# A frequency-mixing kernel: rows of a unit four partitions apart, all signals stored in the first stage, and X of unit 0 ahead of its fourteenth chunk

**Profile.** The page is one execution under the profiler, slowest core; times in us unless marked ns, Lnnn a source line. Parts: engine busy times, 40 slices in busy tenths (PEclk is TensorE's granted clock), DMA queues, the critical chain, the costliest instruction groups (busy, mean ns, idle before and its releaser), DMA issues.

```text
span 356.2 us, 9577 instructions; the slowest of 8 cores (345.9 to 356.2 us)
## 1 busy us (share of the span) xinstructions
PE 295.4 (83%) x4083; PEld 225.8 (63%) x4083; DVE 212.4 (60%) x339; ACT 180.2 (51%) x291; POOL 94.4 (26%) x83
## 2 busy tenths in 40 slices
PE   0969859969999889995999699888697989866593
PEld 0455359825944878784788588767474878522592
DVE  1867896988596766664467546664273676300162
ACT  0889981648264777665366546555271676000000
POOL 4400640974723459710111011100011001110000
PEclk9999987999999999998799989998898999969699
DMA  7994900040002878449549897969174554543034
GB/s 186 292 324 165 237 0 2 17 90 2 0 0 44 164 120 161 144 76 154 112 87 166 121 130 119 159 85 114 41 110 89 96 71 92 98 59 45 6 155 207
DMA packets 28372, 38.66 MB, mean 109 GB/s; under 512 B 6616, under 2 KB 25402, under 8 KB 27834
## 3 DMA queue, kind: packets, MB, share of 16 engines
q1 hardware_dynamic: 23590, 33.68, 43.2%
q0 software_dynamic: 4320, 3.98, 9.0%
q10 hardware_dynamic: 420, 0.39, 0.9%
HBM read 16.03 MB, written 8.45 MB: 69 GB/s over the span
## 4 chain that ended last, share of the span: by engine, by line
PE 53%; DMA 6%; issue 5%; DVE 1%; SPq 0%; ACT 0%
PE mixed L1123 18%; PE ring L1103 18%; PE ring L1140 6%; PE x_bank L1097 5%; PE ring L1159 5%; DMA w_in<-wf 3%; DMA xn<-xn 3%; PE ring L1147 1%; DVE xn L1225 1%; PE x_bank L1132 1%; SPq L1013 0%; ACT packed L1246 0%; DVE wf L1242 0%; DVE xs L1197 0%; DVE x L1238 0%
## 5 line engine op out<-in xcount | busy, mean ns | idle before, releaser
L1246 ACT ACTIVATE hf<-ring 128x512 f32<-128x512 f32 x131 | 71.6, 595 | 76.7 <-PE ring L1103 76.3
L1233 DVE COPY hf<-ring 128x512 f32<-128x512 f32 x125 | 80.9, 685 | 45.1 <-PE ring L1103 45.1
L1123 PE MATMUL mixed<-hf,xs 128*32 128x128 f32 x2046 | 72.1, 282 | 10.9 <-issue 10.9
L1103 PE MATMUL ring<-v_mov,m_sta 128*128 128x128 f16 x1024 | 71.0, 223 | 1.5 <-PEq L226 1.4
L1103 PEld LDWEIGHTS ring<-v_mov,m_sta 128*128 128x128 f16 x1024 | 60.8, 99 | 12.0 <-issue 5.8
L1123 PEld LDWEIGHTS mixed<-hf,xs 128*32 128x32 f32 x2046 | 53.8, 112 | 18.7 <-issue 12.4
L1019 POOL DMA_DIRECT2D w_in<-wf x30 | 20.9, 700 | 150.4 <-DVE wf L1242 150.4
L1246 ACT ACTIVATE xs<-x_bank 64x256 f32<-64x256 f32 x62 | 37.8, 609 | 1.8 <-PE x_bank L1097 0.7
L1225 DVE COPY xn<-mixed 128x512 f32<-128x512 f32 x32 | 22.1, 692 | 17.1 <-PE mixed L1123 17.1
L435 PE MATMUL ring_b<-signs_padded,conv_w 128*128 128x448 bf16 x126 | 26.4, 370 | 4.6 <-DVE x L816 4.6
L1140 PE MATMUL ring<-xn,inv 128*64 128x256 f32 x128 | 21.7, 466 | 9.6 <-DMA xn<-xn 4.7
(11 more groups left out here) (123 smaller groups left out, 320.7 us busy)
## 6 DMA issues: line engine op xcount, KB each, us to landing
xn<-xn SPq DMA_DIRECT2D x62, 128.0 KB, 2.3
z_in<-signals_scratch SPq DMA_DIRECT2D x16, 256.0 KB, 8.6
w_in<-wf POOLq DMA_DIRECT2D x30, 128.0 KB, 7.8
signals_scratch<-w_in SPq DMA_DIRECT2D x7, 512.0 KB, 8.4
out_dram<-x SPq DMA_DIRECT2D x2, 1568.0 KB, 5.2
w_in<-in_c_fwd SPq DMA_DIRECT2D x4, 512.0 KB, 13.6
fwd<-in_c_both SPq DMA_DIRECT2D x16, 128.0 KB, 7.2
x<-in_x SPq DMA_DIRECT2D x2, 896.0 KB, 9.2
```

What stands on the lines that cost most here:

```text
L1103: mm = nc.tensor.matmul(bank[:, 128 * i:128 * i + 128], m_sta[:, 4 * k + i, :], v_mov[:, 2 * UF * u:2 * UF * u + 2 * UF], start=True, stop ...
L1123: mm = nc.tensor.matmul(out[32 * j:32 * j + 32, s], sta, hf[u % 2][:, f], start=(h == 0), stop=(h == HALVES - 1), tile_position=(0, 32 * j))
L1233: copy(hf[u % 2][:, :, :, 4 * k:4 * k + 4], bank.rearrange("p (e r f) -> p f r e", r=2, f=UF)).then_inc(saved[name], 1)
L1246: saver(act, "act", lambda dst, src: nc.scalar.activation(dst, src, ACT.Copy))
```

**Starting point.**

| | us |
|---|---|
| median of 2 timed runs | 355.31 (352.71 to 357.91) |
| the profiled execution, its own time | 358.0 |
| its span on the slowest core (3) | 356.2 |
| PE busy | 295.4 (83%) |
| DVE busy / ACT busy | 212.4 / 180.2 |
| PE idle without a named releaser, in front of the mixing products, 104 to 356 us | 10.9 in 3 waits, the longest 3.9 |
| DMA `w_in<-wf` in the chain that ended last | 5.4% of the 206 us from 150 to 356 us |
| DMA `xn<-xn` in the same stretch | 4.3% |

**Task.**

```python
def _stu_conv(phi, u, n):                      # n = 4096
    sgn = jnp.where(jnp.arange(sl) % 2 == 0, 1.0, -1.0)
    Vf = jnp.fft.rfft(phi, n=n, axis=0)
    Uf_p = jnp.fft.rfft(u, n=n, axis=1)
    Uf_m = jnp.fft.rfft(u * sgn3, n=n, axis=1)
    U_plus = jnp.fft.irfft(Vf[None, :, :, None] * Uf_p[:, :, None, :], n=n, axis=1)[:, :sl]
    U_minus = jnp.fft.irfft(Vf[None, :, :, None] * Uf_m[:, :, None, :], n=n, axis=1)[:, :sl]
    ...
x = x + conv_ref(ln_c(x), ...)
t = to_tokens(x)
out = einsum('btkd,k,kde->bte', U_plus, s, Mpp) + einsum('btkd,k,kde->bte', U_minus, s, Mpm)
out = out + sum(einsum('btd,de->bte', shift(ln_t(t), i), Mu[i]) for i in range(3))
x = from_tokens(t + sum_of_branches_by_hard_weight(out))
```

**Patch.** The change has three parts. First, the rows of a unit lie four partitions apart: unit u takes rows 32*(u//4) + u%4 + 4*j for j from 0 to 7, so a tile is 4 rows at distance 4 instead of 4 neighbours; the constants are permuted to that order, and `z_in` is loaded by two DMAs, one a tile. Second, all 128 rows are stored to the scratch in the first stage, one store a chunk of 4 columns (512 KB), save for the last two chunks, of which 32 rows are stored there and the other 96 behind the loads of units 0 and 1; the loads of units 0 to 3 wait for the stores of the first stage, those from unit 4 on, and the moves to `w_in`, for all. The seven later stores of 16 rows are gone. Third, X of unit 0 and its four copies come ahead of the fourteenth of the 16 matrix chunks of that unit, instead of behind the last, and the dummy matmuls ahead of the last step are 12 instead of 24.

```diff
--- before.py
+++ after.py
@@ -78,12 +78,34 @@
 
 FOLDED = 1
 
-Z_UNITS = 2
-Z_ROWS = Z_UNITS * UNIT_SLOTS * 2
+SPLIT_FROM = NTOK - 2
 V_UNITS = 4
 X_SPLIT = 4 * CW
 HALF_TOP = 14
 EXPONENT = 0x7F800000
+
+ROW_STEP = 4
+ROW_SPAN = ROW_STEP * 2 * UNIT_SLOTS
+TILE_SPAN = ROW_SPAN // UNIT_TILES
+
+def first_row_of(u):
+    return ROW_SPAN * (u // ROW_STEP) + u % ROW_STEP
+
+def tile_rows(u, t):
+    row = first_row_of(u) + TILE_SPAN * t
+    return slice(row, row + TILE_SPAN - ROW_STEP + 1, ROW_STEP)
+
+def row_places():
+
+    r = np.arange(NROW)
+    u, j = r // (2 * UNIT_SLOTS), r % (2 * UNIT_SLOTS)
+    return ROW_SPAN * (u // ROW_STEP) + u % ROW_STEP + ROW_STEP * j
 
 def slot_frequencies(s):
@@ -115,7 +137,7 @@
 
     fwd = np.zeros((NTILE, TILE_SLOTS, 2, NA, 2, 2, TILE_SLOTS, NALPHA))
 
-    both = np.zeros(fwd.shape)
+    both = np.zeros((NTILE, NA, TILE_SLOTS, 2, 2, 2, TILE_SLOTS, NALPHA))
     sign = np.stack([np.ones(NA), (-1.0) ** a])
 
@@ -155,13 +177,15 @@
         for q in range(2):
 
             fwd[t, sl, :, :, q, :, sl, :] = (x * parity[q][:, None]).transpose(0, 2, 1, 3)
-            both[t, sl, :, :, q, :, sl, :] = xb[:, :, q].transpose(0, 2, 1, 3)
+            both[t, :, sl, :, q, :, sl, :] = xb[:, :, q].transpose(2, 0, 1, 3)
 
             v = g[q].reshape(2, 2, 2, NG, HALVES, COLS, NA)
             inv[int(s == 0), :, :, q] = v.transpose(5, 4, 0, 3, 1, 2, 6)
     fwd, both = (t.reshape(NUNIT, UNIT_TILES, 128, 128).transpose(0, 2, 1, 3).reshape(NUNIT, 128, UNIT_TILES * 128)
                  for t in (fwd, both))
     inv = inv.reshape(2, 128, 64).transpose(1, 0, 2).reshape(128, 128)
+    order = np.argsort(row_places())
+    base, turn = base[order], turn[order]
 
     rows = np.zeros((128, 3))
@@ -178,11 +202,17 @@
     last = np.hstack([base.reshape(NROW, -1), np.broadcast_to(first.T.reshape(1, -1), (128, NMASK * NB)),
                       np.broadcast_to(TOK >> np.arange(NBR), (128, NBR))])
     out = {
-        "c_rows": rows, "c_step1": np.hstack([s1, first]), "c_step_last": last, "c_fwd": fwd, "c_both": both, "c_inv": inv,
+        "c_rows": rows, "c_step1": np.hstack([s1, first, s1[:, order]]), "c_step_last": last, "c_fwd": fwd, "c_both": both, "c_inv": inv,
         "c_turn": turn.reshape(NROW, -1),
         "c_ident_center": np.hstack([np.eye(128), center]),
     }
     return {k: np.ascontiguousarray(v, dtype=np.float32) for k, v in out.items()}
+
+def store_signals(eng, d, keep, rows, c):
+    a = slice(ACH * c, ACH * c + ACH)
+    return eng.dma_start(d["signals"][rows, a].rearrange("p a n -> p (a n)"),
+                         keep["w_in"][rows, a].rearrange("p a n -> p (a n)"))
 
 def inverse_root(nc, link, y, root, v, scale, t0, t1):
@@ -275,9 +305,10 @@
         rows = sb("stack_rows", [128, 3])
         row_scale, sc = sb("row_scale", [128, 2]), sb("scales", [128, 12])
         peaks, peak = sb("peaks", [128, 2]), sb("peak", [128, 2])
-        s1_in = sb("s1_in", [NB, NROW + NMASK])
-        s1 = s1_in[:, 0:NROW]
-        first_col = s1_in[:, NROW:]
+
+        s1_in = sb("s1_in", [NB, 2 * NROW + NMASK])
+        s1, s1_placed = s1_in[:, 0:NROW], s1_in[:, NROW + NMASK:]
+        first_col = s1_in[:, NROW:NROW + NMASK]
         s2_in = sb("s2_in", [NROW, 2 * NB + NMASK * NB + NBR])
         base, lengths = s2_in[:, 0:2 * NB].rearrange("p (k b) -> p k b", b=NB), s2_in[:, (2 + NMASK) * NB:]
         first_row = s2_in[:, 2 * NB:(2 + NMASK) * NB].rearrange("p (g b) -> p g b", b=NB)
@@ -372,9 +403,8 @@
 
             for c in range(NTOK):
                 sp.wait_ge(saved["z"], until("z", NPAIR - 1, c))
-                a = slice(ACH * c, ACH * c + ACH)
-                sp.dma_start(d["signals"][0:Z_ROWS, a].rearrange("p a n -> p (a n)"),
-                             keep["w_in"][0:Z_ROWS, a].rearrange("p a n -> p (a n)")).then_inc(keep["first_stored"], 16)
+                store_signals(sp, d, keep, slice(0, NROW if c < SPLIT_FROM else ROW_SPAN), c
+                              ).then_inc(keep["first_stored"], 16)
 
         @block.tensor
         def _(pe):
@@ -769,7 +799,7 @@
                 link(nc.vector.tensor_reduce(branch_length[:], lengths, AX, ALU.add))
                 link(nc.vector.tensor_scalar(mask_cs[:], first_col, branch_length[0:NB, :], None, ALU.is_lt))
                 for g in range(NMASK):
-                    nc.vector.tensor_scalar(step1_masked[:, g, :], s1, mask_cs[:, g:g + 1], None, ALU.mult
+                    nc.vector.tensor_scalar(step1_masked[:, g, :], s1_placed, mask_cs[:, g:g + 1], None, ALU.mult
                                             ).then_inc(step1_done, 1)
                 for k in range(2):
                     link(nc.vector.scalar_tensor_tensor(keep["last"][:, k], first_row, branch_length[:],
@@ -900,7 +930,11 @@
 
-WARM = {("inv", NUNIT - 2, 0): 10, ("inv", NUNIT - 1, 0): 6, ("out", 0, 0): 24}
+EARLY_X = 13
+
+WARM = {("inv", NUNIT - 2, 0): 10, ("inv", NUNIT - 1, 0): 6, ("out", 0, 0): 12}
 
 def frequency_chunks():
@@ -909,11 +943,13 @@
 
     out = []
     for n in range(H_CHUNKS):
+        if n == EARLY_X:
+            out.append((("x", 0, 0), None))
         out.append((("h", 0, n), "dve" if n % 3 == 2 else "act"))
         if n % 2:
             out.append((("xt", 1, n // 2), "dve"))
-    out.append((("x", 0, 0), None))
-    out += [(("xs", 0, k), "act" if k < X_COPIES // 2 else "dve") for k in range(X_COPIES)]
+        if n == EARLY_X:
+            out += [(("xs", 0, k), "act" if k < X_COPIES // 2 else "dve") for k in range(X_COPIES)]
     for it in range(1, NUNIT + 1):
         if 1 < it < NUNIT:
             out.append((("x", it, 0), None))
@@ -977,7 +1013,7 @@
         inv_loaded, turn_loaded, last_built = sem("inv_loaded"), sem("turn_loaded"), sem("last_built")
         y_moved = [sem(f"y_moved{i}") for i in range(2)]
         w_moved = [sem(f"w_moved{i}") for i in range(2)]
-        z_stored = [sem(f"z_stored{i}") for i in range(2)]
+        rest_stored = sem("rest_stored")
         out_stored, zero_columns = sem("out_stored"), sem("zero_columns")
         chunk_ready, mix_ready, x_ready = sem("chunk_ready"), sem("mix_ready"), sem("x_ready")
         packed_done = sem("packed_done")
@@ -1015,8 +1051,7 @@
                               ).then_inc(y_moved[u % 2], 16)
 
         def move_w(eng, u, t, moved):
-            row = 2 * (UNIT_SLOTS * u + TILE_SLOTS * t)
-            eng.dma_start(w_in[row:row + 2 * TILE_SLOTS].rearrange("p a n -> p (a n)"), wf[u % 2][:, t]
+            eng.dma_start(w_in[tile_rows(u, t)].rearrange("p a n -> p (a n)"), wf[u % 2][:, t]
                           ).then_inc(moved, 16)
 
         @block.sync
@@ -1024,28 +1059,20 @@
             def load(u):
                 sp.dma_start(fwd[u % 2][:].rearrange("p t n -> p (t n)"), d["c_both"][u]
                              ).then_inc(z_loaded[u % 2], 16)
-                n = u // Z_UNITS
-                if n:
-                    sp.wait_ge(z_stored[n % 2], 16 * ((n + 1) // 2))
-                else:
-                    sp.wait_ge(keep["first_stored"], 16 * NTOK)
-                rows = slice(2 * UNIT_SLOTS * u, 2 * UNIT_SLOTS * (u + 1))
-                sp.dma_start(z_in[u % 2][:], d["signals"][rows].rearrange("(t p) a n -> (p a) t n", t=UNIT_TILES)
-                             ).then_inc(z_loaded[u % 2], 16)
-
-            def store_signals(n):
-                rows = slice(Z_ROWS * n, Z_ROWS * n + Z_ROWS)
-                sp.dma_start(d["signals"][rows].rearrange("p a n -> p (a n)"),
-                             w_in[rows].rearrange("p a n -> p (a n)")).then_inc(z_stored[n % 2], 16)
+                sp.wait_ge(keep["first_stored"], 16 * NTOK)
+                if u >= ROW_STEP:
+                    sp.wait_ge(rest_stored, 16 * (NTOK - SPLIT_FROM))
+                for t in range(UNIT_TILES):
+                    sp.dma_start(z_in[u % 2][:, t], d["signals"][tile_rows(u, t)]
+                                 .rearrange("j a n -> a j n")).then_inc(z_loaded[u % 2], 16)
 
             for u in range(2):
                 load(u)
-            store_signals(1)
+            for c in range(SPLIT_FROM, NTOK):
+                store_signals(sp, d, keep, slice(ROW_SPAN, NROW), c).then_inc(rest_stored, 16)
             sp.dma_start(inv[:].rearrange("p k n -> p (k n)"), d["c_inv"]).then_inc(inv_loaded, 16)
             sp.dma_start(turn[:].rearrange("p k a -> p (k a)"), d["c_turn"]).then_inc(turn_loaded, 16)
             for u in range(NUNIT):
-                if u % Z_UNITS == 0 and u // Z_UNITS + 2 < NUNIT // Z_UNITS:
-                    store_signals(u // Z_UNITS + 2)
                 if u + 2 < NUNIT:
                     sp.wait_ge(x_ready, u + 1)
                     load(u + 2)
@@ -1080,6 +1107,9 @@
             wait_ready(pool, "xt", 1, NTOK - 1)
             for g in range(NMASK):
                 build_last(g)
+
+            pool.wait_ge(keep["first_stored"], 16 * NTOK)
+            pool.wait_ge(rest_stored, 16 * (NTOK - SPLIT_FROM))
```

(2 more changed lines are left out.)

**Forecast.** It took TensorE, nearly always busy in the second stage, to set the end, with a few stalls in its products and two DMA waits at the tail: 355.3 - 6 - 3 - 1 = 345 us, range 338 to 352.

**Effect.** The kernel now needs 8.8% less time.

The changed kernel takes 324.44 us (median of 11 runs, 321.29 to 325.87), against 359.56 us for the kernel before (10 runs beside them; 352.71 to 370.76). The ratio is 0.9116, 95% interval 0.9047 to 0.9186: 8.8% faster, about three times the step that was forecast. Two more runs of the changed kernel are left out as slow (350.90 us, with the cores of one die at a granted clock of 0.83 to 0.84, and the profiled run of 326.28 us), and the ratio leaves out the seven of the kernel before that were over 1.5% above its fastest, which is why it is not the 0.902 of the two medians. Every run of the changed kernel, these two as well, was faster than every run of the kernel before.

The account below looks back on a forecast made before the run.

Parts of the forecast that it names:

- the step that was forecast: Whole kernel: from 355.3 us to a predicted 345 us; faster by over 2% was given 0.64.
- The tail wait: Ahead of the last step: TensorE's 11.22 us wait for unit 15's move falls to about 5, minus 6 us.
- The stalls inside the products: Second stage's runs of products: lighter DMA traffic removes a third of 10.9 us of stalls, minus 3 us.
- Storing all signals in the first stage: First stage's end: stores land near 119 to 120 us, X begins 1 to 2 us later; with early X about nothing.
- The early X: Second stage's start: three matrix chunks behind X fill a 1.68 us wait; with the stores nothing, plus or minus 1 us.
- The rival for a slower outcome: Second stage's start: scratch lands at 126 us, X starves TensorE 7 to 8 us, clock falls; slower by over 2% 0.05.

**Why the prediction was wrong.**

**The main cause.** The changed kernel is 8.8% faster (ratio 0.9116, interval 0.9047 to 0.9186) because a unit's rows lie four partitions apart. With neighbouring rows put back and all else kept, it took 357.8 us instead of 324.4. While moves into, or copies out of, four neighbouring partitions run, other transfers come late: the moves that the inverse steps wait for, and TensorE's own instructions. The proof is the pair with useless copies added: 357.5 us out of neighbouring partitions, 326.1 us out of spaced ones, with the same packets and bytes. How they hold the others back stays open. The occupied share of the DMA engines alone is not it: with stores of 16 neighbouring rows between the units it was 0.68 in the first half of the products, with 2 idle times of over 1 us on all cores, and with neighbouring rows 0.56, with 24.

**The tail wait, forecast at minus 6 us, plus 1 for the traffic around it.** The mechanism was right: the forecast said that four rows four partitions apart are written faster, and the move's landing fell from 7.8 to 4.7 us and the wait of the slowest core from 11.2 to 4.9. But the whole tail, last product to last step, fell from 26.2 to 15.8 us, 10.4 instead of 7. The forecast priced little more than the final move; the moves of the units before it share the DMA engines at that time. That such traffic reaches into the tail is shown by the useless copies: with them the tail was 22.3 us out of neighbouring partitions and 17.2 us out of spaced ones, though the final moves were spaced in both.

**The stalls inside the products, forecast at minus 3 us.** This is the step that failed. It named late instructions through busy DMA engines as a possible cause, which they are in part, and then took a third of the 10.9 us of idle time ahead of the products on one core, without a reason for the third. It measured 21.3 us (175.3 to 154.0 from the first to the last product). Three things were left out. All of the stalls went, not a third: on the median core 16.3 us of idle time became 1.0. The 10.9 us were of one kind only: on average 8.6 us a core were late instructions, and another 5.5 us were waits ahead of the inverse step, each ended 0.09 us after the landing of the move (`xn<-xn`) that the step needs, which the profile puts down to "issue" or to a VectorE copy. With neighbouring rows put back in the changed kernel this second kind was even the larger one, 10.7 us a core against 2.2. And a stall is paid twice: the clock granted to TensorE was at its lower level (1.2 GHz) for 13.7 us of the products before and for none after on the median core (up to 3.4 us on three cores), and at half the clock that is worth an estimated 6.9 us. 15.3 and 6.9 make 22.2, against the 21.3 measured.

**Storing all signals in the first stage, forecast at about zero.** Near zero, as far as the runs tell. What X needs was stored in time, and X was not starved. With the stores of 96 rows put back between the units the kernel took 328.9 us. Its ratio of 0.9098 can't be told from the changed kernel's, but its median lies 4.5 us higher and three of its four runs lie above all eleven; the products took 154.9 against 154.0 us, so the difference, if there is one, is not in the stalls.

**The early X and the fewer dummy matmuls.** The early X was forecast within 1 us of nothing; the fewer dummy matmuls had no term in the sum. With both undone the kernel took 320.8 us, 3.7 us less, and each of its four runs was faster than all eleven of the changed kernel. The first product came 0.5 us later with the early X, where the chunks behind X wait for the engines that also copy X (1.39 us for VectorE, 0.57 us for ScalarE on one core). The 12 dummy matmuls cover 2.8 us of the tail's wait and leave TensorE idle for 3.2 us; the last step then takes 16.1 us instead of 14.5, with the lower clock (1.2 GHz) in 3.4 us of it on the median core and in none with 24. These 2.1 us are shown by the traces; where the rest of the 3.7 comes from stays open, and the changed kernel's own runs spread over 4.6 us.

**The rival for a slower outcome, near 363 us.** It said that eight cores storing at once would fill the scratch late and starve X. X began 5.4 us into the second stage, on the slowest core, without a wait ahead of it: a store of 512 KB out of all 128 partitions landed in 3.1 us, against 8.4 us for one out of 16 neighbouring partitions before.

**How partitions share.** A move of 128 KB into four rows landed in 7.4 us at distance one, in 5.3 at two and in 4.7 at four. The Trainium skill, "SBUF — State Buffer", section "Door 1: The DMA port swizzle", says that four neighbouring partitions sit behind one of 16 DMA ports, and gives about 27 GB/s for one and 104 GB/s for four. An estimate from that page for 128 KB is 4.8 us through one port and 1.2 us through four, 3.6 us apart. The traces agree in kind and less in size: from distance one to distance four the landing became 2.7 us shorter.

**What to carry to other kernels.**

Look at the partitions of each DMA, not at its bytes alone: here the wait for the last move shrank by about 6 us, while the products, where other transfers had come late, took 21.3 us less. Where a row order is free, lay the rows of one transfer four partitions apart; the constants take the permutation, and the first stage took 116.3 us with it against 116.5. A stall that the profile calls "issue" in the midst of a run of matmuls, at the same matmul on several cores, is likely a late instruction packet. Look at the slow landings of a move and not at its median alone: `xn<-xn` had a median of 2.3 us, and those that TensorE stood waiting for took 7.7 to 10.3. Before pricing a change to the DMA traffic, add up all such idle times, whatever the profile puts them down to, and the time at the lower clock.

**What the runs showed of the hardware.**

Traffic that no stage waits for, 256 KB a unit out of neighbouring partitions, made the program 31.5 us slower than the same traffic out of spaced ones. TensorE stood still for up to 6.75 us for want of instructions. In the 25 stalls of this kind, on the 8 cores of the kernel before, the next matmul came 1.3 to 2.3 us after the end of an instruction packet of 16,384 bytes. And reading from four neighbouring partitions was slow like writing to them: 64 KB landed in 7.6 us, against 4.9 us from spaced ones.
